# A megakernel on eight cores: the experts' weights gathered in three groups instead of two, and the loads behind them keyed to two of the groups

## The chip, the cores and the metric

The kernel runs on eight cores of one Trainium2 chip. Each core has a TensorE (PE) for matmuls and transposes, a VectorE (DVE), a ScalarE (ACT), a GpSimd (POOL), a SyncE (SP) that issues most transfers, and 16 DMA engines that all its queues share. Every core runs the same program on its own 4 of the 32 sequences. The metric is the device time of the slowest core in microseconds.

## The reference, cut to what matters

Four conditional layers are added to a residual stream `x` of 32 sequences, 32 tokens, 512 features, all in float32:

```
x = x + L0(x)   # low-rank adapter, chosen for each sequence (rank 16)
x = x + L1(x)   # einsum('bsi,boi->bso', x, weight[expert of the sequence]), weight: 16 x 512 x 512
x = x + L2(x)   # x @ W.T, and a low-rank part chosen for each sequence
x = x + L3(x)   # attention: Wq (4096x512), Wk, Wv (1024x512), Wo (512x4096), paged k and v caches
```

Layer 1 (L1) is the one that the change touches: each sequence multiplies with a whole 512x512 matrix of its own, so each core fetches four such matrices (1 MB each) by index. L2's `W` is another 1 MB matrix, the same for all. L3's projections need 12 blocks of 1 MB (two for k, two for v, eight for q), and the output projection eight more.

## The kernel before

The program is written by hand, engine by engine; each engine executes its list in order and waits on semaphores. Nothing reorders it.

**The four layers on PE.** After four warming matmuls PE computes L0 (`w0b`, `w0a`), then L1 as four chunks `kc` of 128 input features, in each of them one matmul for each of the four sequences (`w_exp[:, b, kc]`, into PSUM rows of that sequence). Each float32 matmul stands as two records in the trace. Then four transposes of L1's result, L2's low-rank part (`w2a`), L2's base (`w2`) and its second low-rank factor (`w2b`), and the projections `project(m)` of L3, m from 0 to 11, one 1 MB block each. From there on attention fills PE, unit by unit (32 units of one sequence and one k head), and the output projection ends the program.

**The experts' weights.** POOL issues indirect DMAs (`gather`) into `w_exp`, for 128 partitions a row each. Before, they come in two groups: four gathers (one for each sequence) of chunks 0 to 2 from the table `l1_w`, rows of 6 KB, then four of chunk 3 from `l1_w_last`, rows of 2 KB. Each group has its semaphore, `exp_in[0]` and `exp_in[1]`. PE waits for the first ahead of chunk 0 and for the second ahead of chunk 3 (line 823 and behind it). Behind the gathers POOL clears `v_buf` (line 332) and then waits for the end of L1.

**SP's list.** SP issues `ids`, `x_t`, the weights of L0, `w2b`, `w2a`, `norm_w`, then waits for `exp_in[0]` (line 281), issues `w2` (line 282) and goes straight into its loop over the blocks (line 307): four into `w_in`; then, once L1 is done (`l1_done`), four into `w_more`, which lies over the place of `w_exp`; then the next ones as the projections free the first four places.

The queues carry numbers in the profile: q0 (`software_dynamic`) is POOL's, with all gathers; q1 (`hardware_dynamic`) is SP's; q10 is ACT's.

Of the kernel before, what the change touches and what calls it, by code (L numbers as in the profile page):

```python
# [20 lines left out]
B_ALL, S, DM = 32, 32, 512  # L21
B = B_ALL // NCORES
T = B * S
KC = DM // P
# [53 lines left out]
def build(nc, a, out):  # L78
    with ExitStack() as ctx:
# [3 lines left out]
        def sem(name):  # L83
            return ctx.enter_context(nc.semaphore(name))
# [92 lines left out]
        w0b_in, w0a_in, w2a_in, w2_in, w2b_in = (  # L177
            sem("w0b_in"), sem("w0a_in"), sem("w2a_in"), sem("w2_in"), sem("w2b_in"))
        w2b_copied = sem("w2b_copied")
        exp_in = [sem(f"exp_in{h}") for h in range(2)]  # L180
        k_in = [sem(f"k_in{b}") for b in range(B)]
        v_in = [sem(f"v_in{b}") for b in range(B)]
        vn_in = [sem(f"vn_in{b}") for b in range(B)]
# [46 lines left out]
        def block_home(m):  # L230

            return w_more[:, m - WRING] if WRING <= m < 2 * WRING else w_in[:, m % WRING]

        def block_ready(m):

            if WRING <= m < 2 * WRING:
                return more_ready[m - WRING], 16
            return w_ready[m % WRING], 16 * max(m // WRING, 1)
# [8 lines left out]
        def w_low_ready(eng, c):  # L247
            if on_pool[c]:
                eng.wait_ge(w_lo_pool, sum(on_pool[:c + 1]))
            else:  # L250
                eng.wait_ge(w_lo_dve, c + 1 - sum(on_pool[:c + 1]))
# [18 lines left out]
        @block.sync  # L270
        def _(sp):
            sp.dma_start(ids[:], a["ids"]).then_inc(ids_in, 16)
            sp.dma_start(x_t[:], a["x_t"]).then_inc(x_in, 16)
            sp.dma_start(w0b[:], a["l0_b"]).then_inc(w0b_in, 16)
            sp.dma_start(w0a[:], a["l0_a"]).then_inc(w0a_in, 16)

            sp.dma_start(w2b[0:R2], a["l2_b"]).then_inc(w2b_in, 16)
            sp.dma_start(w2a[:], a["l2_a"]).then_inc(w2a_in, 16)
            sp.dma_start(norm_w[:], a["norms"]).then_inc(norm_in, 16)

            sp.wait_ge(exp_in[0], 16 * B)
            sp.dma_start(w2[:], a["l2_w"]).then_inc(w2_in, 16)

            def load_new_values(b):
                sp.wait_ge(v_copied, VB)
                sp.wait_ge(v_padded, b % 2 + 1)
                if b >= 2:

                    sp.wait_ge(pv_done, HK * (b - 1))
                sp.dma_start(v_buf[b % 2][0:S, VCH], v_tok[S * b:S * (b + 1)]).then_inc(vn_in[b], 16)  # L290

            for m in range(NPRO + OB):
                if m == WRING:

                    sp.wait_ge(l1_done, 1)
                elif NPRO <= m < NPRO + WRING:

                    sp.wait_ge(pv_done, (HK // 2, 2 * HK - 4, SPLIT_FROM - 3, SPLIT_FROM - 1)[m - NPRO])
                old = m - (WRING if m >= NPRO else 2 * WRING)
                if 0 <= old < NPRO:  # L300

                    sp.wait_ge(proj_done, old + 1)
                elif old >= NPRO:

                    for c in range(KC * (old - NPRO + 1) - 2, KC * (old - NPRO + 1)):
                        w_low_ready(sp, c)
                sp.dma_start(block_home(m), a["l3_w"][m]).then_inc(block_ready(m)[0], 16)
                if m == NPRO - 1:
                    load_new_values(0)
                    load_new_values(1)  # L310
                if m in (NPRO, NPRO + 1):
                    load_new_values(m - NPRO + 2)

            for h in range(2):
                cols = slice(DM // 2 * h, DM // 2 * (h + 1))
                sp.wait_ge(y_copied, h + 1)
                sp.dma_start(out[:, cols], out_sb[:, cols]).then_inc(out_stored, 16)
            sp.wait_ge(out_stored, 32)


        @block.gpsimd
        def _(pool):
            def gather(dst, table, rows, done):
                pool.indirect_dma_start(dst, None, table, bass.IndirectOffsetOnAxis(rows, 0)).then_inc(done, 16)

            nc.gpsimd.iota(positions[:], pattern=[[1, VCH], [VCH, P]], base=0, channel_multiplier=0).then_inc(numbered, 1)
            pool.wait_ge(idx_ready, 1)

            for h, (kcs, table) in enumerate(((slice(0, KC - 1), "l1_w"), (slice(KC - 1, KC), "l1_w_last"))):
                for b in range(B):  # L330
                    gather(w_exp[:, b, kcs].rearrange("p k n -> p (k n)"), a[table], e_idx[:, b:b + 1], exp_in[h])
            nc.gpsimd.memset(v_buf[0][:, VCH], 0.0).then_inc(v_padded, 1)
            pool.wait_ge(idx_ready, 2)

            def gather_keys(b):
                gather(k_buf[b][:].rearrange("p c n -> p (c n)"), a["k_rows"], kv_idx[:, b:b + 1], k_in[b])

            def gather_values(b):
                gather(v_buf[b % 2][:, 0:VCH].rearrange("p c n -> p (c n)"), a["v_rows"], kv_idx[:, b:b + 1], v_in[b])

            def split_high_ahead(c):

                q, part = c // KC, c % KC
                if c == 0:

                    pool.wait_ge(kt_done, HK)
                if part == 0:
                    pool.wait_ge(*block_ready(NPRO + q))
                nc.gpsimd.tensor_copy(w_hi[:, q % 2, chunk(part)], w_in[:, (NPRO + q) % WRING, chunk(part)]).then_inc(w_hi_pool, 1)

            def place_new_keys(s):

                b, k = s // HK, s % HK
                if s >= 2:

                    pool.wait_ge(s_done, s - 1)
                nc.gpsimd.tensor_copy(k_hi[:, s % 2, L:KEYS], kn_hi[:, k, seq(b)])  # L357
                nc.gpsimd.tensor_copy(k_lo[:, s % 2, L:KEYS], kn_lo[:, k, seq(b)]).then_inc(kn_placed, 1)


            pool.wait_ge(l1_done, 1)
            nc.gpsimd.memset(v_buf[1][:, VCH], 0.0).then_inc(v_padded, 1)

            pool.wait_ge(idx_ready, 3)
            for h, m in enumerate((KB + VB, KB + VB + 2)):

                pool.wait_ge(*block_ready(m))
                gather(k_buf[0][:, 2 * h:2 * h + 2].rearrange("p c n -> p (c n)"), a["k_pairs"], k0_idx[:, h:h + 1], k_in[0])
            pool.wait_ge(kn_lo_done, KB)
            place_new_keys(0)  # L370
            place_new_keys(1)
            for n in range(4, KB + QB):
                pool.wait_ge(roped, n + 1)
                add_halves(nc.gpsimd, n)
                if n == 6:
                    gather_values(0)
                elif n == 8:
                    place_new_keys(2)
            place_new_keys(3)
            pool.wait_ge(proj_done, 2 * WRING)  # L380
            gather_keys(1)
            place_new_keys(4)
            gather_values(1)
            for s in range(5, UNITS):
                place_new_keys(s)
                if s == 6:
                    pool.wait_ge(rn_done, KB + QB)
                    gather_keys(2)
                elif s == HK + 4:

                    pool.wait_ge(pv_done, HK)
                    gather_values(2)
                elif s == 2 * HK - 1:

                    pool.wait_ge(kt_done, 2 * HK)
                    gather_keys(3)
                elif s == 2 * HK + 4:
                    pool.wait_ge(pv_done, 2 * HK)
                    gather_values(3)
                if s % 2 == 0 and HK + 5 <= s < HK + 5 + 2 * AHEAD:  # L400
                    split_high_ahead((s - HK - 5) // 2)
                if s == SPLIT_FROM + 4:

                    pool.wait_ge(pv_done, SPLIT_FROM)
                if s > SPLIT_FROM + 3:
                    for c in range(2 * (s - SPLIT_FROM - 4), 2 * (s - SPLIT_FROM - 4) + 2):
                        split_w_low(pool, nc.gpsimd, c, w_lo_pool)
            for c in range(2 * (UNITS - SPLIT_FROM - 4), OB * KC):
                if on_pool[c]:
                    split_w_low(pool, nc.gpsimd, c, w_lo_pool)  # L410
# [385 lines left out]
        def _(pe):  # L796
# [22 lines left out]

            pe.wait_ge(l0_added, 1)  # L820
            for kc in range(KC):
                if kc == 0:
                    pe.wait_ge(exp_in[0], 16 * B)
                elif kc == KC - 1:
                    pe.wait_ge(exp_in[1], 16 * B)
                for b in range(B):
                    ins = mm(ps[seq(b), L1_OUT], x_t[:, kc, seq(b)], w_exp[:, b, kc], kc == 0, kc == KC - 1)
            ins.then_inc(l1_done, 1)
# [244 lines left out]
```

## Time and profile before

| | us |
|---|---|
| median of 3 runs | 207.42 (207.17 to 207.5) |
| the profiled execution, time | 206.04 |
| its span, slowest core (core 5) | 204.2 |
| spans of all cores | 202.6 to 204.2 |
| PE busy | 183.0 |
| DVE busy | 129.1 |
| ACT busy | 115.4 |
| POOL busy | 59.6 |

The span runs from the first to the last instruction of the slowest core in one profiled execution; 1.8 us of that execution's time lie around it. All times inside the trace count from the span's start.

### The profile page before, as it was taken

The numbers are of one execution on the slowest core, as the hardware profiler recorded it, in microseconds if no ns is written. First come the engines' busy times: TensorE is split into PE (matmuls) and PEld (weight loads), VectorE is DVE, ScalarE is ACT, GpSimd is POOL, SyncE is SP. The second block draws the span as 40 slices with busy tenths as digits, with TensorE's granted clock in tenths as the row PEclk, the third lists the DMA queues.
The fourth block names the chain that finished last, engine by engine and source line by source line (L and its number), as shares of the span: only waits on it lengthen the run. The fifth ranks groups of instructions, "written<-read, shape, count | busy, mean of one in ns | idle before, by whom it ended". The sixth has DMA issues, their size and how long they took to land.

```text
span 204.2 us, 3460 instructions; the slowest of 8 cores (202.6 to 204.2 us)
## 1 busy us (share of the span) xinstructions
PE 183.0 (90%) x1156; PEld 150.0 (73%) x1156; DVE 129.1 (63%) x342; ACT 115.4 (56%) x307; POOL 59.6 (29%) x119
## 2 busy tenths in 40 slices
PE   3612989999999999679999999999999899999993
PEld 3600267444444466578999999999999899999993
DVE  1060041470699899878786778777777997247770
ACT  2024010442765577767776777787777766547761
POOL 4760010011022463272101423242122992002220
PEclk9999999999999999999999999999999999999999
DMA  4999999999999328029989695948424444303701
GB/s 82 335 326 326 379 303 327 335 348 324 347 353 342 111 99 308 6 91 292 297 303 342 242 318 193 281 172 244 170 79 152 186 136 148 133 0 130 281 0 51
DMA packets 6768, 45.41 MB, mean 222 GB/s; under 512 B 960, under 2 KB 1472, under 8 KB 2912
## 3 DMA queue, kind: packets, MB, share of 16 engines
q1 hardware_dynamic: 4416, 24.13, 34.8%
q0 software_dynamic: 2192, 20.97, 31.2%
q8 instruction: 9, 0.15, 0.3%
q10 hardware_dynamic: 144, 0.10, 0.2%
q14 instruction: 7, 0.06, 0.1%
HBM read 44.41 MB, written 0.26 MB: 219 GB/s over the span
## 4 chain that ended last, share of the span: by engine, by line
PE 58%; DVE 6%; ACT 2%; issue 2%; ACTq 0%; DVEq 0%
PE ps L798 44%; PE ps L939 8%; PE ps L911 5%; PE ps L892 1%; DVE sm L701 1%; DVE r_out L679 1%; DVE pr L713 1%; ACT k_hi L474 1%; ACT sq_out L445 1%; DVE k_lo L737 1%; DVE qo_lo L725 1%; DVE r_cos L655 1%; ACT pr L483 0%; DVE stat L667 0%; DVE r_sin L655 0%
## 5 line engine op out<-in xcount | busy, mean ns | idle before, releaser
L798 PE MATMUL ps<-pt,v_buf 128*128 128x128 f32 x320 | 41.0, 275 | 0.0
L798 PEld LDWEIGHTS ps<-pt,v_buf 128*128 128x128 f32 x320 | 38.2, 192 | 0.2 <-issue 0.2
L737 DVE TENSOR_TENSOR k_lo<-ps,k_hi 128x512 fp32r<-128x512 f32 x32 | 22.1, 689 | 16.5 <-ACT k_hi L474 16.5
L492 ACT COPY pt<-ps 128x640 f32<-128x640 f32 x32 | 22.2, 692 | 11.9 <-PE ps L939 11.9
L798 PE MATMUL ps<-w_in,x_t 128*128 128x512 f32 x64 | 28.8, 592 | 0.0
L445 ACT ACTIVATE sq_out<-ps 128x128 f32<-128x128 f32 x40 | 11.1, 278 | 23.6 <-PE ps L798 22.7
L483 ACT ACTIVATE pr<-sm,sm_min 128x544 f32<-128x544 f32 x32 | 24.1, 753 | 0.4 <-DVE sm_min L701 0.4
L798 PE MATMUL ps<-k_hi,qo_hi 128*128 128x288 f32 x64 | 21.7, 339 | 2.8 <-DVE k_lo L737 2.8
L939 PE MATMUL ps<-consts_sb,pr 128*128 128x128 f32 x160 | 22.9, 274 | 0.5 <-DVE pr L713 0.5
L701 DVE CUSTOM_DVE_ANT_0 sm<-ps,mask 128x544 f32<-128x544 f32 x32 | 22.9, 715 | 0.5 <-issue 0.5
L260 POOL TENSOR_TENSOR w_lo<-w_in,w_hi 128x512 fp32r<-128x512 f32 x11 | 15.2, 1391 | 25.8 <-ACT w_hi L509 25.0
L357 POOL CAST k_hi<-kn_hi 128x32 fp32r<-128x32 f32 x32 | 7.3, 227 | 51.3 <-PE ps L798 41.1
L798 PEld LDWEIGHTS ps<-w_in,x_t 128*128 128x128 f32 x64 | 11.6, 190 | 12.0 <-issue 12.0
L713 DVE TENSOR_SCALAR pr<-pr,row_inv 128x544 f32<-128x544 f32 x32 | 19.6, 613 | 1.1
L939 PEld LDWEIGHTS ps<-consts_sb,pr 128*128 128x128 f32 x160 | 18.1, 140 | 1.4 <-DVE pr L713 0.9
L911 PE MATMUL ps<-consts_sb,k_buf 128*128 128x128 f32 x128 | 19.1, 273 | 0.0
L474 ACT CAST k_hi<-ps 128x512 fp32r<-128x512 f32 x32 | 18.3, 573 | 0.9 <-PE ps L911 0.9
L798 PE MATMUL ps<-k_lo,qo_hi 128*128 128x288 f32 x64 | 18.5, 289 | 0.0
L798 PE MATMUL ps<-k_hi,qo_lo 128*128 128x288 f32 x64 | 18.4, 287 | 0.0
L498 ACT CAST qo_hi<-ps 128x128 fp32r<-128x128 f32 x32 | 8.5, 266 | 15.1 <-PE ps L798 15.1
L260 DVE TENSOR_TENSOR w_lo<-w_in,w_hi 128x512 fp32r<-128x512 f32 x21 | 13.3, 692 | 3.6 <-ACT w_hi L509 3.6
L911 PEld LDWEIGHTS ps<-consts_sb,k_buf 128*128 128x128 f32 x128 | 15.0, 141 | 0.6 <-issue 0.5
(102 smaller groups left out, 324.7 us busy)
## 6 DMA issues: line engine op xcount, KB each, us to landing
w_in<-in_l_w SPq DMA_DIRECT2D x16, 1024.0 KB, 11.6
w_more<-in_l_w SPq DMA_DIRECT2D x4, 1024.0 KB, 19.6
w<-in_l_w SPq DMA_DIRECT2D x1, 1024.0 KB, 6.0
v_buf<-v_tok SPq DMA_DIRECT2D x4, 128.0 KB, 13.1
w2a<-in_l_a SPq DMA_DIRECT2D x1, 320.0 KB, 6.5
x_t<-in_x_t SPq DMA_DIRECT2D x1, 256.0 KB, 4.2
w0b<-in_l_b SPq DMA_DIRECT2D x1, 256.0 KB, 4.5
w0a<-in_l_a SPq DMA_DIRECT2D x1, 256.0 KB, 5.2
```

The lines of the kernel that those rows point to most:

```text
L260: ops.tensor_tensor(w_lo[:, q % 2, chunk(part)], w_in[:, (NPRO + q) % WRING, chunk(part)], w_hi[:, q % 2, chunk(part)].bitcast(F32), ALU.s ...
L445: nc.scalar.activation(sq_out[:], ps[:, PROJ[m], tile(h)], ACT.Square, accum_out=stat[:, n % 2, SQ, h:h + 1]).then_inc(sq_done, 1)
L474: nc.scalar.copy(k_hi[:, s % 2, 0:L], ps[:, KT_BANK[s]]).then_inc(k_hi_done, 1)
L483: nc.scalar.activation(pr[:, s % 2, 0:KEYS], sm[:, s % 2], ACT.Exp, bias=sm_min[:, s % 2:s % 2 + 1], scale=-1.0, accum_out=row_sum[:, s % ...
L492: nc.scalar.copy(pt[:, s % 2], ps[:, PT_A:PT_B + 1].rearrange("p b n -> p (b n)")[:, 0:KPAD]).then_inc(pt_copied, 1)
L498: nc.scalar.copy(unit(qo_hi, s), ps[:, O_BANK, 0:P]).then_inc(o_hi_done, 1)
L701: nc.vector.tensor_tensor_reduce(out=sm[:, p], in0=ps[:, 0:2].rearrange("p b n -> p (b n)")[:, SC:SC + KEYS], in1=mask[:, b % 2], scale=-S ...
L713: nc.vector.tensor_scalar(pr[:, p, 0:KEYS], pr[:, p, 0:KEYS], row_inv[:, p:p + 1], None, ALU.mult).then_inc(p_normed, 1)
L737: nc.vector.tensor_tensor(k_lo[:, s % 2, 0:L], ps[:, KT_BANK[s]], k_hi[:, s % 2, 0:L].bitcast(F32), ALU.subtract).then_inc(k_lo_done, 1)
L798: return nc.tensor.matmul(o, lhsT, rhs, start=start, stop=stop)
L911: ins = nc.tensor.transpose(ps[:, KT_BANK[s], tile(c)], k_buf[b][:, c, tile(k)], ident)
L939: ins = nc.tensor.transpose(o, pr[:, s % 2, tile(c)], ident)
```

## The change

The first of the two groups of gathers is split: chunks 0 and 1 (table `l1_w`, now with rows of 4 KB), chunk 2 (a new table `l1_w_third`, rows of 2 KB) and chunk 3 (`l1_w_last` as before). There are twelve gathers instead of eight, in the order of the groups, and three semaphores. PE waits for the first ahead of chunk 0, for the second ahead of chunk 2 and for the third ahead of chunk 3. SP still asks for `w2` when the first group has landed, which is now two chunks, and gets a wait for the second group ahead of the blocks, which is then at three chunks. Nothing else is changed; the tables are cut on the host.

```
-        exp_in = [sem(f"exp_in{h}") for h in range(2)]
+        exp_in = [sem(f"exp_in{h}") for h in range(3)]
...
             sp.wait_ge(exp_in[0], 16 * B)
             sp.dma_start(w2[:], a["l2_w"]).then_inc(w2_in, 16)
+            sp.wait_ge(exp_in[1], 16 * B)
...
-            for h, (kcs, table) in enumerate(((slice(0, KC - 1), "l1_w"), (slice(KC - 1, KC), "l1_w_last"))):
+            for h, (kcs, table) in enumerate(((slice(0, 2), "l1_w"), (slice(2, 3), "l1_w_third"), (slice(3, 4), "l1_w_last"))):
                 for b in range(B):
                     gather(w_exp[:, b, kcs].rearrange("p k n -> p (k n)"), a[table], e_idx[:, b:b + 1], exp_in[h])
...
             for kc in range(KC):
-                if kc == 0:
-                    pe.wait_ge(exp_in[0], 16 * B)
-                elif kc == KC - 1:
-                    pe.wait_ge(exp_in[1], 16 * B)
+                if kc != 1:
+                    pe.wait_ge(exp_in[max(kc - 1, 0)], 16 * B)
...
-        "l1_w": l1_w[:, :, :KC - 1].reshape(-1, (KC - 1) * DM), "l1_w_last": l1_w[:, :, KC - 1].reshape(-1, DM),
+        "l1_w": l1_w[:, :, :2].reshape(-1, 2 * DM), "l1_w_third": l1_w[:, :, 2].reshape(-1, DM), "l1_w_last": l1_w[:, :, KC - 1].reshape(-1, DM),
```

On POOL, from the first gather to the wait for L1's end, before (names are destination and sources; sizes are partitions x elements):

```order
L324 DMA w_exp<-in_l_w,e_idx 128x1536 [waits idx_ready]
L324 DMA w_exp<-in_l_w,e_idx 128x1536 x3
L324 DMA w_exp<-in_l_w_last,e_idx 128x512 x4
L332 MEMSET v_buf_60 128x1024
L362 MEMSET v_buf_62 128x1024 [waits l1_done,idx_ready]
```

and now:

```order
L325 DMA w_exp<-in_l_w,e_idx 128x1024 [waits idx_ready]
L325 DMA w_exp<-in_l_w,e_idx 128x1024 x3
L325 DMA w_exp<-in_l_w_third,e_idx 128x512 x4
L325 DMA w_exp<-in_l_w_last,e_idx 128x512 x4
L333 MEMSET v_buf_60 128x1024
L363 MEMSET v_buf_62 128x1024 [waits l1_done,idx_ready]
```

The four gathers of chunk 3 moved behind four new ones. On SP, around the request for `w2` (here `w_55`), as a difference of before and now, the lines taken out:

```order
 L279 DMA norm_w<-in_norms 128x256
 L282 DMA w_55<-in_l_w 128x2048 [waits exp_in0]
-L307 DMA w_in<-in_l_w 128x2048 x4
-L307 DMA w_more<-in_l_w 128x2048 [waits l1_done]
-L307 DMA w_more<-in_l_w 128x2048 x3
```

On the same engine, the lines that stand in their place now:

```order
+L308 DMA w_in<-in_l_w 128x2048 [waits exp_in1]
+L308 DMA w_in<-in_l_w 128x2048 x3
+L308 DMA w_more<-in_l_w 128x2048 [waits l1_done]
+L308 DMA w_more<-in_l_w 128x2048 x3
```

The first of the four blocks has got a wait of its own, and the three behind it stand behind that.

## Rows read from the trace of the kernel before

**Rows 1.** The page: span; busy us (share) xinstructions of each engine.

```profile
span 204.2 us, 3460 instructions; the slowest of 8 cores (202.6 to 204.2 us)
PE 183.0 (90%) x1156; PEld 150.0 (73%) x1156; DVE 129.1 (63%) x342; ACT 115.4 (56%) x307; POOL 59.6 (29%) x119
```

**Rows 2.** PE's waits, 0 to 70 us: waiter, releaser: us, times, longest.

```profile
PE ps L798 <- DMA w_exp<-in_l_w,e_idx: 8.2, 1, 8.2
```

**Rows 3.** PE's waits, 33 to 110 us.

```profile
PE ps L798 <- DVE k_lo L737: 2.8, 2, 1.7
PE ps L892 <- DVE r_out L679: 0.9, 3, 0.4
```

**Rows 4.** Timeline, 0 to 72 us: start, us, engine, line, operation [idle before].

```profile
3.39 1.11 POOL L324 DMA_INDIRECT w_exp<-in_l_w,e_idx  x1 [2.00 <-DVE kv_idx L575]
...
8.92 2.05 PE L798 MATMUL ps<-low,w0a 128*128 128x128 f32 x8 [0.55 <-DVE low L596]
...
12.09 0.95 POOL L324 DMA_INDIRECT w_exp<-in_l_w_last,e_idx  x1 [0.27 <-issue]
...
19.04 0.33 SPq L282 DMA_DIRECT2D w<-in_l_w  x1
...
19.16 6.51 PE L798 MATMUL ps<-w_exp,x_t 128*32 128x512 f32 x32 [8.19 <-DMA w_exp<-in_l_w,e_idx]
19.41 2.19 SPq L307 DMA_DIRECT2D w_in<-in_l_w  x4
...
25.73 2.08 SPq L307 DMA_DIRECT2D w_more<-in_l_w  x4
...
28.69 2.05 PE L798 MATMUL ps<-x_t,w 128*128 128x128 f32 x16
...
33.26 13.90 PE L798 MATMUL ps<-w_in,x_t 128*128 128x512 f32 x32
...
47.43 3.60 PE L798 MATMUL ps<-w_more,x_t 128*128 128x512 f32 x8
```

**Rows 5.** DMA issues at 12.09, 19.04, 19.41, 25.73: KB each, us to landing.

```profile
w_exp<-in_l_w_last,e_idx POOLq DMA_INDIRECT x1, 10.4
...
w<-in_l_w SPq DMA_DIRECT2D x1, 1024.0 KB, 6.0
...
w_in<-in_l_w SPq DMA_DIRECT2D x1, 1024.0 KB, 8.3
...
w_more<-in_l_w SPq DMA_DIRECT2D x1, 1024.0 KB, 15.3
```

**Rows 6.** Queues' packets, MB, share: 7:8, 7:14.5, 7:17.6, 14.5:17.6, 19.2:20.4, 20.4:22 (three rows).

```profile
q0 software_dynamic: 5, 0.03, 11.1%
...
q0 software_dynamic: 370, 2.08, 84.1%
...
q0 software_dynamic: 563, 3.13, 90.6%
...
DMA packets 193, 1.05 MB, mean 340 GB/s; under 512 B 19, under 2 KB 19, under 8 KB 193
...
q1 hardware_dynamic: 1, 0.01, 6.7%
...
DMA packets 102, 0.50 MB, mean 315 GB/s; under 512 B 19, under 2 KB 19, under 8 KB 62
...
q1 hardware_dynamic: 40, 0.33, 63.3%
q0 software_dynamic: 62, 0.18, 30.0%
```

**Rows 7.** The same, 47 to 59 us, both queues full.

```profile
q0 software_dynamic: 267, 2.00, 50.5%
q1 hardware_dynamic: 276, 2.01, 46.7%
```

**Rows 8.** The cores: span, mean granted clock.

```profile
core 5: 204.2 us, clock 1.000
```

**Rows 9.** Tile w_exp, L1's matmuls: ns min/median/max, first and last start.

```profile
L798 PE MATMUL ps<-w_exp,x_t x32: 593/1061/1062, 19.2 to 25.1; 128*32 128x512 f32 x32
```

**Rows 10.** Timeline of core 2, L1's matmuls.

```profile
19.00 5.01 PE L798 MATMUL ps<-w_exp,x_t 128*32 128x512 f32 x32 [7.46 <-DMA w_exp<-in_l_w,e_idx]
```

## The prediction, made before the changed kernel ran

> **What bounds the kernel now.** The page first: TensorE (PE) is busy for 183.0 of 204.2 us, nothing else comes near [rows 1]. Its waits in the first 70 us have one large member: 8.2 us for a gather of the experts' weights [rows 2]; from 33 to 110 us only 3.7 us of waits are left, all for VectorE, none for a transfer [rows 3]. So the time is the start of L1's matmuls plus a nearly closed row of PE work, and the timeline of the first 50 us is where a change of the gathers must be read [rows 4]. There PE ends layer 0 at about 10.97 (8.92 + 2.05) and does nothing until 19.16, when the first group (three quarters of the weights) has landed; SyncE (SP), which waits for the same semaphore, asks for `w2` at 19.04 and for four blocks from 19.41. L1 then runs without a stop for 6.51 us, to 25.67. Its last quarter starts 12 of 16 slots in, near 24.05, and the second group was there before: its last gather, issued at 12.09, took 10.4 us, to 22.5 [rows 4, 5]. The spare is 1.5 us.
>
> The gathers wait for bytes, not for their issue: their queue (q0) moved 2.08 MB by 14.5 us and 3.13 MB by 17.6, at 340 GB/s in between, which is all that the 16 DMA engines then moved [rows 6]. All weights are 4 x 128 rows x 8 KB = 4.19 MB, the old first group 3.15 MB.
>
> **What the change does, part by part.**
>
> *First group smaller, 3.15 to 2.10 MB.* The old group's bytes were through at 17.6 and its semaphore was seen at 19.04: 1.44 us between last bytes and landing. The new group's are through at 14.5, so it lands at about 15.95. PE starts at 16.05 instead of 19.16, a gain of 3.1 us at this point, if no later group takes it back. The first two chunks take half of 6.51, 3.25 us, to 19.3.
>
> *Second group, chunk 2 (1.05 MB).* In the old kernel 1.05 MB stood behind the first group in the same queue, `w2` was asked for at the same moment, and they landed 22.5 - 19.04 = 3.46 us later. The same here gives 19.4: a wait of 0.1 us, and chunk 2 ends near 21.1.
>
> *`w2` earlier.* SP asks for it at 15.95, not at 19.04. Its first packet came 1.36 us after the request (19.04 to 20.4, with one packet of q1 in 19.2 to 20.4) [rows 6], so from 17.3 us the queue of SP (q1) is active. `w2` was no bound before (25.0 by 19.04 + 6.0; used at 28.69 [rows 4, 5]), so its earliness earns nothing, but it takes bandwidth while half of the weights are not yet in.
>
> *Blocks behind the second group.* They are asked for at 19.4, as before (19.41), and their packets can follow from 20.8. SP's queue is 1.05 MB of `w2` and 4.19 MB of blocks: 5.24 MB.
>
> *Third group, chunk 3 (1.05 MB).* Here lies the cost. By 17.3 q0 has moved 2.08 + 2.8 us x 0.34 = 3.03 MB; 1.16 MB are left, nearly the whole third group, and from there both queues feed the same 16 engines. How they share is to be seen twice. From 47 to 59 us, both full, q0 sent 267 packets and q1 276, 2.00 and 2.01 MB [rows 7]: packet against packet, half and half, because both had packets of about 8 KB. From 20.4 to 22 us q1 sent 40 packets with 0.33 MB, 8.2 KB each, and q0 62 packets, of which 19 are the tiny ones under 512 B, with 0.18 MB in the other 43: 4.2 KB each [rows 6]. Again nearly one for one, but with q0's half as large. A third group of the same row length then gets a third of the bytes: 0.34 / 3 = 0.113 MB per us. 1.16 MB take 10.3 us, to 27.6; with 1.44 us to the landing, 29.0. `w2` at the other two thirds is through at 17.3 + 1.05 / 0.227 = 21.9, later than the blocks' first packet can come (20.8), so q1 has no gap in which q0 could catch up.
>
> Chunk 3 therefore starts at 29.1, not 24.05, and takes 1.63 us (a quarter of 6.51): L1 ends at 30.7 instead of 25.67, **+5.1 us**. The bounds of this term come from the share: no loss at all to q1 gives 1.16 / 0.34 = 3.4 us and a landing at 22.1; half of the bytes, as in [rows 7], 6.8 us and 25.5; a third, 29.0. I take the third, since the nearest row has this very row length.
>
> *TensorE's level.* The granted clock reads 1.000 for the core [rows 8], yet the same matmul of L1 took 1061 ns at the median and 593 at the least [rows 9], and 128x128 ones took 2.05 us for 8 records before the wait and for 16 after it [rows 4]: a factor of two, the two levels 1.2 and 2.4 GHz. After the idle 8.2 us L1 ran almost wholly at the lower one on this core (6.51 us), while another core, idle 7.5 us, did it in 5.01 [rows 10]. The new wait before chunk 3 is of the same kind (21.1 to 29.1, 8 us). Chunk 3 is then slow as before, but the work behind it, fast before, may start slow: if it all ran low as L1 did on this core, for 6 us from 29.1, the 4.4 us behind 30.7 would hold half the work: a loss of at most 2.2 us; at least 0, as nothing forces the low level there. I take the middle, **+1.0**.
>
> *Four more gathers on GpSimd (POOL).* The eight start at 3.39 and end with 12.09, 1.22 us apart; four more put the last at 16.97. Behind them on POOL stands a memset and then a wait for L1's end: nothing. The first gather's packets came 4 us or so after its issue (5 of them in 7 to 8 us) [rows 6], so the last's can flow from 21.5, at which time more than half a group is still ahead of it. Nothing added; if the queue were free (the no-loss case) the last gather alone would wait: landing 21.5 + 0.8 + 1.4 = 23.7 at worst.
>
> *What is late next.* Blocks: the first landed at 27.7 (19.41 + 8.3) and is used at 33.26, the first of `w_more` at 41.0 and is used at 47.43 [rows 4, 5]. The DMA engines never pause, the bytes are the same, so they land about when they did, and PE, later than before, doesn't wait for them. With 5.6 us to spare they would also have covered a gain. Later rows have no slack on PE to absorb the shift [rows 3]: it reaches the end whole.
>
> **Sum.** -3.1 at the start, +8.2 before the last chunk (29.1 for 20.9 had it followed on at once), +1.0 of level: +6.1 us. The profiled execution took 206.04 us (span 204.2), 1.4 below the median of 207.42; 212.1 against the one, 213.5 against the other. I predict 213.5.
>
> **Rivals.**
>
> *The gathers are not slowed (faster).* If q0 kept its bytes, because SP's requests reach the engines later than 1.4 us or q0 goes first, the third group lands between 22.1 and 23.7, L1 ends at 23.8 to 25.4: 0.3 to 1.8 us earlier, about 206.1. For it: the second group before lost little to q1. Against: only 0.18 MB of it was left when q1 began. It decides below a landing of 24.0.
>
> *Shared by bytes.* Landing at 25.5, L1's end at 27.2, +1.5, and with half a microsecond of level about 209.4. For it: [rows 7]; against: the packets' sizes in 20.4 to 22.
>
> *A whole turn each.* If each engine took its share of one transfer whole before it turned to the other queue, a gather of 256 KB (16 KB for each engine) would stand against a block's 64 KB: a fifth for q0, 1.16 / 0.068 = 17 us, landing 35.8, L1's end 37.5, +11.8 and +1.0: about 220. Against: 43 data packets of q0 passed beside 40 of q1 in 1.6 us. The Trainium skill, "DMA: Bandwidth & Descriptors", section "Queues, rings and completion order", states that an engine takes turns between its queues by packets, and drains a whole one of some 9 to 17 descriptors before it switches, which would be this case; the rows before agree on turns, but hardly on turns as long as that.
>
> *It changes nothing*: a landing just at 24.0, no mechanism of its own.
>
> **Chances.** A third of the bytes: 0.66 (210.9 to 216.5 with the level's bounds and a landing a microsecond off either way). By bytes: 0.13. Not slowed: 0.13. Whole turn: 0.05. Nothing: 0.03. About 0.2% is what a measurement of this kernel can tell from no change. Slower 0.84, same 0.03, faster 0.13. The range 208.8 to 217.0 leaves out the faster rival and the whole turn, 0.18.
>
> **What would show it.** Right: SP's `w2` issue near 16; PE's start on L1 near 16.1; hardly a wait before chunk 2; some 8 us of PE idle before chunk 3, so that its waits for `w_exp` come to about 13 us in place of 8.2; in 17 to 27 us twice as many MB in q1 as in q0; the first block landing near 28. Wrong: a third group in by 24, or q0 moving more than q1 in that stretch. If the third group lands at 29 and the time is still the same, the row of PE work had slack that I don't see.

## The result, and the profile after

| | before | after |
|---|---|---|
| median | 207.46 us | 212.99 us |
| ratio, 95% interval | | 1.0274, 1.0251 to 1.0296 |
| span of the slowest core in the profiled execution | 204.2 (core 5) | 211.3 (core 3) |

The change is slower by 5.5 us; 213.5 was forecast. Medians here are over all executions of a kernel, ratios leave out executions in a slower state, over 1.5% above the kernel's fastest or with one die at a lower clock. The page, of core 3:

```profile
span 211.3 us, 3464 instructions; the slowest of 8 cores (208.8 to 211.3 us)
PE 185.9 (88%) x1156; PEld 152.6 (72%) x1156; DVE 128.6 (61%) x342; ACT 115.4 (55%) x307; POOL 63.3 (30%) x123
PEclk9999965999999999999999999999999999999999
```

PE is busy 2.9 us longer with the same instructions, and the row of the granted clock says where: in the sixth and seventh of 40 slices, 26 to 37 us. The rows ahead of the prediction are of core 5, so core 5 is followed here too. Its waits to 70 us, to set beside [rows 2]:

```profile
PE ps L799 <- DMA w_exp<-in_l_w_last,e_idx: 5.4, 1, 5.4
PE ps L799 <- DMA w_exp<-in_l_w,e_idx: 3.9, 1, 3.9
```

One wait of 8.2 us has become two, 9.3 in all. And its timeline, for [rows 4]:

```profile
15.89 0.33 SPq L282 DMA_DIRECT2D w<-in_l_w  x1
...
16.01 5.25 PE L799 MATMUL ps<-w_exp,x_t 128*32 128x512 f32 x24 [3.89 <-DMA w_exp<-in_l_w,e_idx]
...
19.21 2.17 SPq L308 DMA_DIRECT2D w_in<-in_l_w  x4
...
26.61 1.94 PE L799 MATMUL ps<-w_exp,x_t 128*32 128x512 f32 x8 [5.35 <-DMA w_exp<-in_l_w_last,e_idx]
...
32.96 2.86 PE L799 MATMUL ps<-x_t,w 128*128 128x128 f32 x16
...
38.34 13.90 PE L799 MATMUL ps<-w_in,x_t 128*128 128x512 f32 x32
```

L1 starts 3.15 us earlier (16.01 for 19.16) and the second group is there at 19.21, when SP asks for the blocks. The first three chunks end at 21.26, then PE stands until the third group has landed. L1 ends at 28.55 (before 25.67, +2.9) and the first projection starts at 38.34 (before 33.26, +5.1): the stretch between them grew from 7.6 to 9.8 us. The span of this core went from 204.2 to 209.4 us, +5.2, so the work behind the first projection took as long as it did. On core 3, the slowest, the stretch grew more: L1's end moved from 25.51 (19.61 + 5.90) to 29.40, the first projection from 33.10 to 40.29.

```profile
27.51 1.89 PE L799 MATMUL ps<-w_exp,x_t 128*32 128x512 f32 x8 [5.29 <-DMA w_exp<-in_l_w_last,e_idx]
...
40.29 12.18 PE L799 MATMUL ps<-w_in,x_t 128*128 128x512 f32 x28
```

The clock behind it: stretches of core 5 after (length, busy us of each engine with its instructions, then granted clock, DMA share, GB/s):

```profile
27.00:33.00 6.00, 5.26 (x29) 2.74 (x21) 0.78 (x2) 0.65 (x2) 0.95 (x1) 0.50 1.01 336
34.00:38.00 4.00, 4.00 (x34) 4.00 (x34) 1.42 (x9) 0.00 (x0) 0.00 (x0) 0.92 0.98 317
```

and the stretch that holds the same work before:

```profile
25.00:33.00 8.00, 7.11 (x66) 5.84 (x59) 3.03 (x14) 0.65 (x2) 0.95 (x1) 1.00 1.02 316
```

0.50 is the lower of the two levels, 1.2 GHz for 2.4. Before, PE had climbed to the higher level inside L1 and stayed there; after, it climbed, stood idle for the third group, and fell. On core 5 it had only just climbed: the granted clock reads 1.00 in 16 to 20 us, though nearly all of L1's records there take 1061 ns, and only the last ones ahead of the wait are shorter, down to 957; over 20 to 26 us, most of which is the wait, it reads 0.87.

Why the third group comes so late is in the queues of core 5, to be read against [rows 6]; the stretches are 15.9 to 18, 18 to 19 and 19 to 26 us:

```profile
q0 software_dynamic: 197, 0.65, 99.6%
...
q1 hardware_dynamic: 1, 0.01, 4.8%
...
DMA packets 439, 2.33 MB, mean 332 GB/s; under 512 B 67, under 2 KB 67, under 8 KB 243
## 3 DMA queue, kind: packets, MB, share of 16 engines
q1 hardware_dynamic: 212, 1.61, 71.9%
q0 software_dynamic: 227, 0.72, 29.7%
```

From 19 to 26 us the two queues sent nearly the same number of packets (without the 67 under 512 B, 176 of about 4 KB beside 196 of 8 KB), and q0 got 0.72 of 2.33 MB, 31%. At its full rate it would have needed 2.2 us for that. The last gather was 9.6 us under way (16.98 to 26.6), `w2` 9.3 us instead of 6.0. That is core 5. In 21 to 25 us, in which both queues are busy on every core, q0 got 16 to 37% of the bytes, the least on core 3, and there by no means packet for packet:

```profile
q1 hardware_dynamic: 140, 1.07, 83.9%
q0 software_dynamic: 70, 0.20, 17.5%
```

### The profile page after: what moved, and what is told of

Read it like the earlier page. It is cut to its first block, busy times and chain, and to the rows that moved or that the text cites. A ratio compares the mean times of both kernels' runs of the same rounds, so it can differ in the third digit from the quotient of the medians.

```text
span 211.3 us, 3464 instructions; the slowest of 8 cores (208.8 to 211.3 us)
## 1 busy us (share of the span) xinstructions
PE 185.9 (88%) x1156; PEld 152.6 (72%) x1156; DVE 128.6 (61%) x342; ACT 115.4 (55%) x307; POOL 63.3 (30%) x123
## 4 chain that ended last, share of the span: by engine, by line
PE 56%; DVE 6%; ACT 2%; issue 2%; ACTq 0%; DVEq 0%
PE ps L799 43%; PE ps L938 8%; PE ps L910 5%; PE ps L891 1%; DVE sm L702 1%; DVE r_out L680 1%; DVE pr L714 1%; ACT k_hi L475 1%; ACT sq_out L446 1%; DVE k_lo L738 1%; DVE qo_lo L726 1%; DVE r_cos L656 1%; ACT pr L484 0%; DVE stat L668 0%; DVE r_sin L656 0%
## 5 line engine op out<-in xcount | busy, mean ns | idle before, releaser
L799 PE MATMUL ps<-w_in,x_t 128*128 128x512 f32 x64 | 28.8, 592 | 0.0
L484 ACT ACTIVATE pr<-sm,sm_min 128x544 f32<-128x544 f32 x32 | 24.1, 753 | 0.4 <-DVE sm_min L702 0.4
L260 POOL TENSOR_TENSOR w_lo<-w_in,w_hi 128x512 fp32r<-128x512 f32 x11 | 15.1, 1388 | 25.8 <-ACT w_hi L510 25.1
L799 PE MATMUL ps<-w_exp,x_t 128*32 128x512 f32 x32 | 6.0, 882 | 11.4 <-issue 6.2
```

What stands on the lines that cost most here:

```text
L260: ops.tensor_tensor(w_lo[:, q % 2, chunk(part)], w_in[:, (NPRO + q) % WRING, chunk(part)], w_hi[:, q % 2, chunk(part)].bitcast(F32), ALU.s ...
L484: nc.scalar.activation(pr[:, s % 2, 0:KEYS], sm[:, s % 2], ACT.Exp, bias=sm_min[:, s % 2:s % 2 + 1], scale=-1.0, accum_out=row_sum[:, s % ...
L799: return nc.tensor.matmul(o, lhsT, rhs, start=start, stop=stop)
```

## The experiments

The theory (A): SP's packets take turns one for one with the gathers' shorter ones, so whatever SP asks for ahead of the last gathers holds those up; and the idle time that follows drops PE to its lower level. Against it: twelve gathers cost more than eight by themselves (B); the blocks, not `w2`, do the harm (C); the later blocks are what costs (D); and for the second half, that L2's stretch is long for a reason other than the level. Each ratio is against executions of the kernel before made beside that run (their medians lie between 207.09 and 207.47 us). In the table, chunk 3 and first projection are the earliest and the latest start among the eight cores of the profiled execution, and the clock is the least and the greatest mean of a core.

| kernel | us | ratio (95%) | chunk 3 | first projection | clock |
|---|---|---|---|---|---|
| before | 207.46 | 1 | 23.0 to 24.5 | 31.6 to 33.3 | 1.000 |
| the change | 212.99 | 1.0274 (1.0251 to 1.0296) | 26.3 to 28.1 | 37.8 to 40.3 | 0.973 to 0.984 |
| e1_all_behind_third | 210.98 | 1.0172 (1.0130 to 1.0215) | 22.7 to 24.1 | 32.1 to 37.8 | 0.975 to 1.000 |
| e2_blocks_behind_third | 211.23 | 1.0187 (1.0157 to 1.0216) | 25.5 to 26.4 | 36.9 to 38.4 | 0.973 to 0.984 |
| e3_no_second_wait | 214.09 | 1.0336 (1.0283 to 1.0390) | 25.7 to 29.9 | 37.3 to 41.2 | 0.967 to 0.976 |
| e4_two_groups_block_wait | 207.29 | 0.9997 (0.9980 to 1.0015) | 24.4 to 25.7 | 33.0 to 34.3 | 0.999 to 1.000 |
| e5_warm_third | 213.49 | 1.0304 (1.0281 to 1.0326) | 26.7 to 28.8 | 35.4 to 40.5 | 0.975 to 1.000 |
| e6_short_rows | 214.40 | 1.0361 (1.0319 to 1.0402) | 25.6 to 29.5 | 36.5 to 40.3 | 0.968 to 0.976 |
| e7_before_warm | 207.49 | 1.0014 (0.9991 to 1.0036) | 23.1 to 25.0 | 32.1 to 35.1 | 0.983 to 1.000 |
| e8_warm_longer | 212.58 | 1.0231 (1.0191 to 1.0270) | | | |
| e9_both_behind_second | 209.06 | 1.0065 (1.0036 to 1.0093) | 22.5 to 24.1 | 31.4 to 35.9 | 0.972 to 1.000 |
| e10_second_then_third | 209.08 | 1.0061 (1.0031 to 1.0092) | 22.7 to 23.7 | 31.6 to 35.0 | 0.981 to 1.000 |
| e11_second_third_warm | 208.93 | 1.0045 (1.0010 to 1.0081) | 23.5 to 25.3 | 32.2 to 33.9 | 0.997 to 1.000 |
| e12_warm_22 | 212.05 | none | 26.3 to 28.8 | 35.0 to 38.8 | 0.984 to 1.000 |

**All of SP's requests behind the third group.**

```
-            sp.wait_ge(exp_in[0], 16 * B)
+            sp.wait_ge(exp_in[2], 16 * B)
             sp.dma_start(w2[:], a["l2_w"]).then_inc(w2_in, 16)
-            sp.wait_ge(exp_in[1], 16 * B)
```

> The three groups stay; SP asks for w2 and the blocks only when the third group has landed, so nothing of SP's queue is beside the gathers. Theory A (the third group is late because SP's packets take turns with its own on the same engines): by 14.5 us half of the weights, by 20.7 all are through at 0.34 MB per us, the third group lands at 22 to 23.5 instead of 26.6 to 28; L1 ends near 24, w2 then lands near 28 and holds L2 for less than a microsecond, TensorE stays at its higher level: 206.0 to 208.0 us. Theory B (twelve gathers cost more than eight: late issue, short rows): the third group lands at 26 or later as before, w2 later still: 213 to 216.

The landing is A's: chunk 3 starts at 22.7 to 24.1 us, with all twelve gathers; B falls. The time isn't A's, and the timeline of core 5 shows why:

```profile
22.67 0.33 SPq L282 DMA_DIRECT2D w<-in_l_w  x1
22.70 1.06 PE L798 MATMUL ps<-w_exp,x_t 128*32 128x512 f32 x8 [0.59 <-DMA w_exp<-in_l_w_last,e_idx]
...
28.40 2.05 PE L798 MATMUL ps<-x_t,w 128*128 128x128 f32 x16 [1.54 <-DMA w<-in_l_w]
```

`w2`, asked for at 22.67, now holds up L2 (1.5 us here, 3.2 on core 3), and five cores fell from 1.000. The three that did not, 1, 5 and 6, had spans of 207.1, 205.4 and 203.9 us; the slowest of the five had 208.8. Core 5 kept the level, and its first projection is a little earlier than before (32.96 for 33.26), but the ninth block, asked for at 36.59, takes 28.0 us to land, PE waits 1.5 us for it, and the span is 205.4 us for 204.2.

**`w2` behind the first group, the blocks behind the third.**

```
-            sp.wait_ge(exp_in[1], 16 * B)
+            sp.wait_ge(exp_in[2], 16 * B)
```

> The three groups stay, w2 is asked for behind the first group as in the change, the blocks only behind the third. Theory A: w2 alone takes 2/3 of the bytes for some 4.6 us, then the gathers have the engines to themselves: third group in at 24 to 25.5, L1 ends at 26 to 27, some of the lower level remains: 208.0 to 210.5 us. If w2 alone did all the harm: 213; if the blocks alone: 207.

Later than A said: 25.5 to 26.4, only some 1.1 us ahead of the change, and the time, 211.23, is outside A's range too. `w2` alone holds up the third group by most of what the change loses; C is not the main part.

**The change without SP's new wait.**

```
-            sp.wait_ge(exp_in[1], 16 * B)
```

> The change without SP's new wait: w2 and the four blocks are asked for in one go behind the first group. Theory A: w2's 1 MB keeps SP's queue full past the second group's landing anyway, so the third group is as late as in the change: 212.5 to 214. Rival C (the wait for the second group keeps the blocks off the third): the third group is later still, 215 or more.

214.09, just above A's range and short of C. The intervals of this kernel and the change (1.0283 to 1.0390, 1.0251 to 1.0296) overlap: by the medians the new wait of SP is worth about a microsecond, but it could be nothing.

**SP's wait alone, with the two old groups.**

```
             sp.dma_start(w2[:], a["l2_w"]).then_inc(w2_in, 16)
+            sp.wait_ge(exp_in[1], 16 * B)
```

> The kernel before with SP's part of the change alone: two groups of gathers, w2 behind the first, the blocks behind the second (asked for at 22.6 instead of 19.4). Theory A: the last gathers meet w2's packets as they did, the first block lands at about 28.5 instead of 27.7 and is used at 33: 207.1 to 207.8. Rival D (the blocks' later request is what costs): slower by 2 us or more, with waits of TensorE for the blocks.

No difference, 0.9980 to 1.0015. D falls, and the harm lies in the split, which lets `w2` start early.

**Matmuls of the identity in the gap, 16, 30 and 22 of them.**

```
             for kc in range(KC):
+                if kc == KC - 1:
+                    keep_warm(16)
                 if kc != 1:
```

`keep_warm(n)` issues n matmuls whose results nothing reads; the other two runs differ only in n.

> The change, with 16 matmuls of the identity (results unused) on TensorE between the third chunk and the wait for the third group, so that TensorE isn't idle there. The landing is unchanged. Theory A's second half (the wait drops TensorE to its lower level and everything up to the first projection then takes about twice as long): chunk 3 takes 1 us instead of 1.9, L2's stretch 7.6 instead of near 11: 209.0 to 210.0 us. If L2's stretch is long for another reason (late w2, the rivalry of transfers): 212.5 to 213.5.

By its time the same as the change, as the rival has it, but the cores parted. Granted clocks and spans of two of them, then their timelines, core 1 ahead of core 5:

```profile
core 1: 206.4 us, clock 1.000
...
core 5: 211.1 us, clock 0.976
```

```profile
21.08 3.84 PE L799 MATMUL ps<-consts_sb 128*128 128x128 f32 x32
26.73 1.06 PE L799 MATMUL ps<-w_exp,x_t 128*32 128x512 f32 x8 [1.82 <-DMA w_exp<-in_l_w_last,e_idx]
...
30.82 2.05 PE L799 MATMUL ps<-x_t,w 128*128 128x128 f32 x16
...
35.39 10.04 PE L799 MATMUL ps<-w_in,x_t 128*128 128x512 f32 x23
```

```profile
21.01 3.84 PE L799 MATMUL ps<-consts_sb 128*128 128x128 f32 x32
27.48 1.94 PE L799 MATMUL ps<-w_exp,x_t 128*32 128x512 f32 x8 [2.63 <-DMA w_exp<-in_l_w_last,e_idx]
...
33.83 3.76 PE L799 MATMUL ps<-x_t,w 128*128 128x128 f32 x16
...
40.11 5.32 PE L799 MATMUL ps<-w_in,x_t 128*128 128x512 f32 x12
```

Chunk 3 starts 0.75 us later on core 5, the first projection 4.72 us later. From chunk 3 to the first projection it is 8.66 us on core 1 and 12.63 on core 5, with the same instructions: 4 us for the level. The stretch 30 to 36 us of each says it outright:

```profile
30.00:36.00 6.00, 6.00 (x55) 5.44 (x55) 2.69 (x13) 0.00 (x0) 0.00 (x0) 1.00 1.02 321
```

```profile
30.00:36.00 6.00, 5.75 (x30) 4.78 (x31) 2.64 (x13) 0.13 (x1) 0.52 (x1) 0.50 1.02 329
```

> As the kernel with 16 matmuls of the identity ahead of the wait for the third group, but with 30: in that run the three cores whose third group came before 27.3 us stayed at granted clock 1.000 and had 8.65 us from chunk 3 to the first projection and spans of 206.4 to 206.9, while the others, with 28 us or later, fell and had 11 us or more. If the idle time is the cause of the level, 30 cover all cores: 8.65 us everywhere, spans of 206 to 208, 208.5 to 210.0 us in all. If the level falls for another reason: some cores fall again, 212.5 to 214.

The time is not as expected: 212.58. Thirty take 30/16 of 3.84, 7.2 us, from about 21, so they end at 28 or later and hold chunk 3 up by themselves. The level is: in the execution of 211.13 us all eight cores held 0.999 or more, with spans of 207.1 to 209.3.

> The change with 22 matmuls of the identity ahead of the wait for the third group: more than the 16 that left some cores uncovered, less than the 30 that themselves held chunk 3 up (7.42 us on three cores). Landing as in the change, 26.3 to 28.3. If the wait is what lowers the level: 8.65 us from chunk 3 to the first projection on all cores, spans of 206 to 208.3, 209.0 to 210.7 us; what is then left against the kernel before, 2 to 3 us, is the landing alone. If not: 212.5 to 213.5.

Half as expected. In the profiled execution (211.7 us) five cores held 0.998 or more and had spans of 205.9 to 208.3, three fell and had 209.7 to 209.9. Here are one of the three and one of the five:

```profile
core 0: 209.9 us, clock 0.984
...
core 4: 205.9 us, clock 1.000
```

Their chunks 3, again core 0 ahead of core 4:

```profile
27.31 1.06 PE L799 MATMUL ps<-w_exp,x_t 128*32 128x512 f32 x8 [1.67 <-DMA w_exp<-in_l_w_last,e_idx]
...
26.29 1.06 PE L799 MATMUL ps<-w_exp,x_t 128*32 128x512 f32 x8
```

The gap that the 22 matmuls left ahead of chunk 3 was 0 to 0.62 us on the five cores that held, and 1.67 to 2.46 us on the three that fell; with 16 it had been 1.06 to 1.89 and 1.45 to 3.64 us. From chunk 3 to the first projection the five took 8.65 us, the three 9.84 to 11.48. In another execution all eight held 0.999 or more: spans of 206.4 to 207.4, and 209.19 us. So with the level kept the change costs about 1.7 us against 207.47 (its landing); that is a single execution, and the 208.3 us of the five cores above would make it an estimated 2.6 (208.3 and the 1.8 us around the span). A fallen core is the slowest and brings back the rest. For the median of 212.05 there is no interval.

**Shorter rows for `w2` and the first blocks.**

```
-            sp.dma_start(w2[:], a["l2_w"]).then_inc(w2_in, 16)
+            for kc in range(KC):
+                sp.dma_start(w2[:, kc], a["l2_w"][:, kc]).then_inc(w2_in, 16)
...
+                if m < WRING:
+                    for kc in range(KC):
+                        sp.dma_start(block_home(m)[:, chunk(kc)], a["l3_w"][m][:, chunk(kc)]).then_inc(block_ready(m)[0], 16)
```

> The change, with w2 and the first four blocks asked for in four pieces each, one chunk of features at a time, so that their rows are 2 KB instead of 8 KB; bytes and waits are the same. Theory A with turns packet by packet: SP's queue gets half or a third of the bytes instead of two thirds, the third group lands at 23.5 to 25.5, L1 ends 2 to 3 us earlier and less of the low level follows: 207.5 to 210.5 us. If the engines shared by bytes, or by whole transfers of one engine: landing as in the change or later, 212.5 to 214.

Slower than A said. (The waits for `w2` and these blocks count the four pieces.) Core 5, 18 to 20, 20 to 22 and 22 to 24 us:

```profile
DMA packets 219, 0.71 MB, mean 355 GB/s; under 512 B 45, under 2 KB 45, under 8 KB 219
...
DMA packets 181, 0.46 MB, mean 232 GB/s; under 512 B 25, under 2 KB 25, under 8 KB 181
## 3 DMA queue, kind: packets, MB, share of 16 engines
q1 hardware_dynamic: 85, 0.17, 69.7%
q0 software_dynamic: 96, 0.29, 39.8%
...
q1 hardware_dynamic: 172, 0.31, 69.3%
q0 software_dynamic: 49, 0.18, 22.4%
```

In the second stretch the packets again go nearly one for one, and now the gathers get 0.29 of 0.46 MB; but in the third SP sends 172 packets beside 49, and the gathers get 0.18 of 0.49 MB. And in the second stretch the engines moved 232 GB/s, where they had moved 355 with the gathers alone and 332 in 19 to 26 us of the change; why is open, as the same 2 KB rows of SP went at 384 GB/s in 30 to 34 us. So one for one, on which A's forecast for this run rests, does not hold here as a rule; that SP's queue takes bytes from the gathers does.

**The kernel before, kept busy ahead of L1.**

```
+            keep_warm(20)
             pe.wait_ge(l0_added, 1)
```

> The kernel before, with 20 matmuls of the identity (results unused) on TensorE ahead of the wait for layer 0's sum and the first group, where it is idle for 8.2 us. If that idle time puts TensorE at its lower level, L1 takes 3.4 to 4.4 us instead of 5.0 to 6.5 and waits for the second group at 22.5 at most: end of L1 at 23.4 instead of 25.7, 205.0 to 206.2 us. If not: 207.4.

The same as before, 0.9991 to 1.0036. L1 is faster and gains nothing; core 4:

```profile
19.73 2.78 PE L798 MATMUL ps<-w_exp,x_t 128*32 128x512 f32 x24 [2.06 <-DMA w_exp<-in_l_w,e_idx]
23.39 1.07 PE L798 MATMUL ps<-w_exp,x_t 128*32 128x512 f32 x8 [0.89 <-DMA w_exp<-in_l_w_last,e_idx]
```

Three chunks took 2.78 us instead of some 4 to 5, and chunk 3 waited for the last gathers. L1's end before lay at 24.0 to 25.7 on the eight cores; with the last gathers at 22.5 (core 5) and a fast chunk of 1.07 it could be 23.6. On core 5 that is 2.1 us; there was never more to gain. And behind L1 PE then waited for what it had not waited for before: for `w2` 0.6 to 1.7 us on cores 0, 2, 5 and 7, for blocks 0.3 to 1.1 us on cores 0, 4, 5 and 7.

**SP's requests where they were in time: behind the second of three groups.**

```
-            sp.wait_ge(exp_in[0], 16 * B)
-            sp.dma_start(w2[:], a["l2_w"]).then_inc(w2_in, 16)
             sp.wait_ge(exp_in[1], 16 * B)
+            sp.dma_start(w2[:], a["l2_w"]).then_inc(w2_in, 16)
```

> Three groups, but SP asks for w2 and then the blocks only behind the second group, at about 19.5 us, which is when the kernel before asked for them (three chunks landed). Theory A: SP's first packets come at 21 to 22.5 us, when nearly all of the third group is through, as before; third group in at 22.5 to 23.5, TensorE idle for 1 to 2 us only and not at the lower level; L1 ends at 23.6 to 24.6 (before: 24.0 to 25.7): 206.0 to 207.3 us. Theory B (twelve gathers cost more than eight): third group at 25 or later, 209 or more.

The landing as A said, 22.5 to 24.1: with the same three groups and twelve gathers, only the moment of `w2` moved, and 4 us of the third group's delay are gone. The time is 209.06, above the kernel before. Core 5 shows what was hoped for, with a span of 202.4 us (chunk 3, first projection), and core 6, 207.3 us, what took it away (waits of 15 to 70 us, and the longer of the two):

```profile
22.84 1.06 PE L798 MATMUL ps<-w_exp,x_t 128*32 128x512 f32 x8 [0.82 <-DMA w_exp<-in_l_w_last,e_idx]
...
31.50 13.90 PE L798 MATMUL ps<-w_in,x_t 128*128 128x512 f32 x32
```

```profile
PE ps L798 <- DMA w_in<-in_l_w: 3.1, 2, 2.1
...
64.83 3.49 PE L798 MATMUL ps<-w_in,x_t 128*128 128x512 f32 x4 [2.14 <-DMA w_in<-in_l_w]
```

A PE that is 1.5 us earlier meets blocks that are not. The longer wait is for the ninth block, the first that goes into a freed place. In the kernel before core 6 had 0.5 us to spare there: asked for at 36.46, the block took 25.8 us, to 62.26, and was used at 62.76. Now PE stands idle for it, and the granted clock is 0.83 in 60 to 70 us (1.00 before); the four records take 3.49 us instead of 1.88. On four other cores (1, 2, 3, 7) the granted clock fell to 0.972 to 0.983, on core 3 ahead of L1 already.

Then `w2` behind the second group and the blocks behind the third:

```
-            sp.wait_ge(exp_in[0], 16 * B)
+            sp.wait_ge(exp_in[1], 16 * B)
             sp.dma_start(w2[:], a["l2_w"]).then_inc(w2_in, 16)
-            sp.wait_ge(exp_in[1], 16 * B)
+            sp.wait_ge(exp_in[2], 16 * B)
```

> Three groups, w2 behind the second, the blocks behind the third. Theory A: w2 meets only the end of the third group, the blocks (asked for at 23, their packets from 24.5 on) queue up behind w2 without a gap: L1 and w2 as in the kernel with both behind the second, the first block in at 28 to 29, used at 31 to 32: 206.0 to 207.3 us, the same within 0.3. If w2 alone beside the last MB of gathers is enough to hold them up: 208 or more.

As the one before, 209.08; the place of the blocks makes no difference once `w2` comes late.

And the same with eight matmuls of the identity on PE besides:

```
+                if kc == KC - 1:
+                    keep_warm(8)
                 if kc != 1:
```

> Three groups, w2 behind the second, blocks behind the third, and 8 matmuls of the identity ahead of chunk 3, 2.1 us at the higher level, for the gap of 1.4 to 2.8 us that was there. Theory A with the level: third group in at 22.7 to 23.7, granted clock 1.000 through L1 and L2 on all cores, first projection at 31.5 to 33 (before: 31.6 to 33.3), spans of 203 to 204.5 and 206.3 to 207.3 us. If earlier work on TensorE is always paid back (late w2, late blocks, a lower level further on): 207.5 to 209.

The level held in the profiled execution (0.997 to 1.000, 207.06 us), but the eight matmuls take 2 us where the gap was 1.4 to 2.8, so chunk 3 came at 23.5 to 25.3 and the first projection no earlier than before. Median 208.93. No version tried beats the kernel before.

## Why the prediction was right, and where it was wrong

The time (213.5 for 212.99) and the sign hold, but two terms of the sum were off in opposite directions, and their errors nearly cancel; that 213.5 came so near is in part luck.

*The first and the second group* hold: PE's start on L1 at 16.05 forecast, 16.01 measured; second group 19.4, and SP's blocks 19.21.

*The third group* was mis-sized: landing 29.0 forecast, 26.6 measured; L1's end +5.1 forecast, +2.9 on core 5. The share is as forecast on the core that the forecast was made for (a third, measured 31% in 19 to 26 us), but it is no constant: 16 to 37% on the eight cores. The step that failed is "its first packet came 1.36 us after the request", taken over from [rows 6]: after the change it came 3.0 us after (asked at 15.89, first packet at 18.9). In those 1.6 us more q0 moved another half megabyte alone. With 18.9 for 17.3 the same sum has 0.62 MB left, 5.5 us at 0.113, and lands at 25.8 (18.9 + 5.5 + 1.44), near the 26.6 measured. The wait total of "about 13 us" for `w_exp` was 9.3 for the same reason. The eight cores agree: 1.0 to 2.4 us before, 2.4 to 3.5 after. Why the request took longer to reach the engines is open, as no run separates it; what differed is what q0 still had to move when SP asked, on core 5 0.6 MB before and 1.7 after.

*The level* was mis-sized the other way: +1.0 forecast, at most 2.2. From L1's end to the first projection it was +2.2 on core 5 (9.8 for 7.6), and +3.3 on core 3 (10.9 for 7.6), beyond the bound. The step that failed is "for 6 us from 29.1", taken over from L1's 6.51 us at the lower level. Core 5 fell in the wait and was back within 34 to 38 us (0.92); core 3 fell only as its chunk 3 began (0.90 in 26 to 28 us) and was back only near the end of 36 to 38 (0.54), so some 8 us of the lower level lay behind its L1, where the bound has 4.4. The runs with 16 and 22 matmuls in the gap show the level as the cause: the cores whose gap was filled kept it and took 8.65 us from chunk 3 to the first projection, and with the level kept on all cores some 1.7 to 2.6 us of the 5.5 remain. So the level is the larger part once chunk 3's own slowness (1.94 us for 1.06) is counted with it; the forecast, which put chunk 3 into the landing's term, had it as the smaller.

*What was costed at nothing* held: four more gathers on POOL (e9 has them too, with chunk 3 at 22.5 to 24.1), SP's block wait (e4), the blocks behind (first landing 29.4, forecast near 28, no wait for it), and the rest of PE's row: from 38 to 110 us core 5 waits 3.7 us, as in [rows 3]. What does not hold, though it cost nothing here, is that the blocks' 5.6 us to spare "would also have covered a gain": it was read from the first block, and the ninth has less, 0.5 us on core 6 (e9).

*Rivals.* "Not slowed" is out: a landing of 26.6 against 24.0. "By bytes" is out by 16 to 37% against a half. "A whole turn each" is out by its landing of 35.8 against 28.1 at the latest, and on core 5 by 227 packets beside 212 with a third of the bytes. How the turns go beyond core 5 is not settled: core 3 sent one packet of q0 for two of q1, and its 16% is less than that rival's fifth. The rule of the Trainium skill, "DMA: Bandwidth & Descriptors", section "Queues, rings and completion order", that an engine takes turns between its queues by packets, agrees with core 5's 19 to 26 us, if a packet is what the profile counts; 140 packets beside 70 on core 3 and 172 beside 49 with SP's short rows do not show it.

## What to carry to other kernels

A transfer that is asked for early shares the DMA engines with those that are needed first, and here it took more than its half: the gathers, with packets half as long as SP's, were left 16 to 37% of the bytes. So hold a later layer's weights back until the last gather is nearly through, not until the first is. Splitting a load to start earlier helps only if the last piece arrives no later: L1 needed all its bytes, and had some 2 us to gain at the most. Before counting on a gain, look for the spare time of every later load and not only of the first: the ninth block had 0.5 us on one core, and PE, once earlier, waited for it. And before a wait is split in two, look at what TensorE's granted clock does behind each: filling the idle stretch ahead of L1 won nothing, the one inside it cost another 2 to 4 us.

## What the runs showed that was not expected

A request of SP reached the engines after 1.36 us before and after 3.0 us in the changed kernel, both on core 5 and both behind gathers that kept the engines busy, but with 0.6 and 1.7 MB of them still to come; with all gathers landed (e1) it took 0.94. The same 16 matmuls filled most of the gap on some cores and less of it on others, as the third group landed at 26.7 to 28.8 us within one execution, and the granted clocks parted. With blocks and `w2` cut into 2 KB rows, what the 16 engines moved fell from 355 to 232 GB/s within 2 us, though the rows alone do not explain it: later they went at 384. And matmuls at the higher level in L1 won the kernel before nothing: making them fast (2.78 for some 4 to 5 us) left the time where it was, as PE then waited for the last gathers, for `w2` or for blocks.
